# Quantised ffn weight in a buffer of its own, ScalarE's order of the last two head groups, and an earlier, narrower k/v product

### What does this kernel compute?

```python
x = x + L0_xattn(_layernorm(x), ctx, mask, pos_bias, ln_weight, w_q, w_k, w_v, w_out)
x = x + L0_ffn(_layernorm(x), weight)
x = x + L1_xattn(_layernorm(x), ctx, ctx, Wq, Wk, Wv, Wo)
x = x + L1_ffn(_layernorm(x), lora_A, lora_B, W, bias, lora_weights)

def L0_xattn(hidden, kv, mask, pos_bias, ln_weight, w_q, w_k, w_v, w_out):   # 32 heads of 128
    xn = rmsnorm(hidden) * ln_weight
    q, k, v = xn @ w_q.T, kv @ w_k.T, kv @ w_v.T
    p = softmax(where(mask, q @ k.T + pos_bias, -inf))
    return hidden + (where(mask, p, 0) @ v) @ w_out.T

def L0_ffn(act, weight):                                    # weight 512x512
    w_scale = max(abs(weight), axis=-1) / 127;  w_q = round(weight / w_scale)
    a_scale = max(abs(act), axis=-1) / 127;     x_q = round(act / a_scale)
    return ((x_q @ w_q.T) * (a_scale * w_scale.T)).astype(float16)

def L1_xattn(query, key, value, Wq, Wk, Wv, Wo):            # 32 heads of 16, 8 kv heads
    q, k, v = query @ Wq, key @ Wk, value @ Wv              # Wk, Wv are 512x128
    return softmax(q @ repeat(k).T * 16 ** -0.5) @ repeat(v) @ Wo

def L1_ffn(x, lora_A, lora_B, W, bias, lora_weights):
    return x @ W.T + bias + sum_n(2 * lora_weights[n] * (x @ lora_A[n].T) @ lora_B[n].T)
```

### What does the change do?

The ffn weight leaves the piece list and is loaded into a buffer `spare` of 128x2048, behind o of group 4, with a semaphore of its own. The LoRA matrices, the broadcast bias and `wsb` are quarters of that same buffer; their loads are issued behind wq1's and wait for `w_rounded`. VectorE takes the ffn scales in group 5 and scales and rounds in group 6. ScalarE copies `wkv` behind the last exponentials (not ahead of group 6's attention copy) and `wq1` behind the k/v results (not ahead of the last probabilities). The k/v product uses each k column once (256 columns, packed when the high and low parts are made, in two instructions each) and stands ahead of the last out projection; ScalarE duplicates k when it copies the result. The row of weight scales is broadcast by TensorE from `wscale` itself, without GpSimd's diagonal products. The transposes of group 7's probabilities follow group 6's out projection and no longer stand inside it.

```diff
 HV = HD1 + 1
 KVC = 3 * P
+KVN = 2 * P
 SCALE1 = float(HD1) ** -0.5
...
 N_RAW = 5
 N_SPLIT = 6
+FFN_LOAD = 4
...
 for _g in range(G):
     PIECES += [(m, _g + 2) for m in "kqv" if _g + 2 < G]
-    PIECES += ([("ffn", 0)] if _g == G - 5 else []) + [("o", _g)]
+    PIECES += [("o", _g)]
 PIECES += [("wkv", 0), ("wq1", 0), ("wo1", 0), ("w1", 0)]
 L0_PIECES = [p for p in PIECES if p[0] in "qkvo"]
-SPLIT_PIECES = [p for p in PIECES if p[0] != "ffn"]
+SPLIT_PIECES = PIECES
...
         ffn8 = sb("ffn8", [P, DC, D], BF16)
         ffnT = sb("ffnT", [P, DC, D], BF16)
-        lora_down, lora_up = sb("lora_down", [P, D], F32), sb("lora_up", [P, D], F32)
+        spare = sb("spare", [P, WC], F32)
+        lora_down, lora_up, row_b, wsb = [spare[:, i * D:(i + 1) * D] for i in range(4)]
         lora_weight = sb("lora_weight", [P, 1], F32)
-        row_b = sb("row_b", [P, D], F32)
         wscale, winv = sb("wscale", [P, DC], F32), sb("winv", [P, DC], F32)
-        wsb = sb("wsb", [P, D], F32)
         ident, identb = sb("ident", [P, P], F32), sb("identb", [P, P], BF16)
-        ones = sb("ones", [P, P], F32)
         mhalf = sb("mhalf", [P, 1], F32)
...
         def lo_ready(piece):
-            return (w_rounded, 1) if piece[0] == "ffn" else place(lo_sem, lo_on, piece)
+            return place(lo_sem, lo_on, piece)
...
         def part(piece, i):
-            cols = DC * KVC if piece[0] == "wkv" else WC
+            cols = DC * KVN if piece[0] == "wkv" else WC
             return ring[SPLIT_PIECES.index(piece) % N_SPLIT][i][:, 0:cols]
+
+        def k_columns(tile, n):
+
+            step = (n - P) // 2
+            return tile.rearrange("p (c n) -> p c n", c=DC)[:, :, 0:2 * step]\
+                .rearrange("p c (j n) -> p c j n", j=2)[:, :, :, 0:HALF]
+
+        def v_columns(tile, n):
+
+            return tile.rearrange("p (c n) -> p c n", c=DC)[:, :, n - P:n]
+
+        KV_CUTS = (k_columns, v_columns)
...
                     sp.wait_ge(*lo_ready(PIECES[i - N_RAW]))
                 src = (w0[L0_PIECES.index(piece)] if piece[0] in "qkvo" else
-                       {"wkv": wkv, "ffn": ffn_w, "wq1": wq1, "wo1": wo1, "w1": w1T}[piece[0]])
+                       {"wkv": wkv, "wq1": wq1, "wo1": wo1, "w1": w1T}[piece[0]])
                 sp.dma_start(source(piece), src).then_inc(raw_in[i % N_RAW], 16)
...
             sp.dma_start(craw[:, :, :], ctxT).then_inc(c_in, 16)
             load(("k", 0))
-            sp.dma_start(row_b[:, :], lnw.partition_broadcast(P)).then_inc(lnw_in, 16)
+            sp.dma_start(row_b, lnw.partition_broadcast(P)).then_inc(lnw_in, 16)
             load(("v", 0))
...
                 if piece == ("o", G - 3):
                     load_bias(G - 1)
-                if piece == ("o", G - 1):
-                    sp.dma_start(lora_down[:, :], lora_a).then_inc(lora_in, 16)
-                    sp.dma_start(lora_up[:, :], lora_b).then_inc(lora_in, 16)
+                if piece == ("o", FFN_LOAD):
+                    sp.wait_ge(xn_done, 1)
+                    sp.dma_start(spare[:, :], ffn_w).then_inc(ffn_in, 16)
+                if piece == ("wq1", 0):
+                    sp.wait_ge(w_rounded, 1)
+                    sp.dma_start(lora_down, lora_a).then_inc(lora_in, 16)
+                    sp.dma_start(lora_up, lora_b).then_inc(lora_in, 16)
                     sp.dma_start(lora_weight[:, :], lora_w).then_inc(loraw_in, 16)
-
-                    sp.wait_ge(xn_done, 1)
-                    sp.dma_start(row_b[:, :], bias1.partition_broadcast(P)).then_inc(bias_in, 16)
+                    sp.dma_start(row_b, bias1.partition_broadcast(P)).then_inc(bias_in, 16)
             for e in range(2):
...
                 if piece[0] != "w1":
                     pool.wait_ge(*hi_ready(piece))
-                src, n = source(piece), (KVC if piece[0] == "wkv" else GC)
+                if piece[0] == "wkv":
+                    for cut in KV_CUTS:
+                        ins = pool.tensor_tensor(cut(part(piece, 1), KVN), cut(source(piece), KVC),
+                                                 cut(part(piece, 0), KVN).bitcast(F32), ALU.subtract)
+                    ins.then_inc(lo_sem["pool"], 1)
+                    return
+                src, n = source(piece), GC
                 for c in range(DC):
...
                 add_mask(g)
-            pool.wait_ge(wscale_done, 1)
-            pool.wait_ge(c_lo, 1)
-            for c in range(DC):
-                pool.tensor_tensor(wsdiag[:, c * P:(c + 1) * P], ident[:, :],
-                                   wscale[:, c:c + 1].to_broadcast([P, P]), ALU.mult).then_inc(diag_done, 1)
             lo(("wkv", 0))
...
                 if slot_free(piece):
                     act.wait_ge(*slot_free(piece))
+                if piece[0] == "wkv":
+                    act.activation(k_columns(part(piece, 0), KVN), k_columns(source(piece), KVC), ACT.Copy)
+                    copy(v_columns(part(piece, 0), KVN), v_columns(source(piece), KVC), hi_sem["act"])
+                    return
                 copy(part(piece, 0), source(piece), hi_sem["act"])
...
                 else:
                     hi(("o", G - 1))
-            hi(("wkv", 0))
             attn_hi(G - 2)
             exps(G - 1)
+            hi(("wkv", 0))
+            evac_probs(G - 1)
+            act.wait_ge(wsb_t, 1)
+            act.wait_ge(w_rounded, 1)
+            copy(wsb, pS[:, :], wsb_out)
+            attn_hi(G - 1)
+            act.wait_ge(kv_done, 1)
+            copy(k1sb.rearrange("p (r j n) -> p r j n", r=2, j=2),
+                 pK[:, 0:P].rearrange("p (r n) -> p r n", r=2).unsqueeze(2).to_broadcast([P, 2, 2, HALF]), k1_out)
+            copy(v1[:, :, 0:HD1], pK[:, P:KVN].rearrange("p (g d) -> p g d", g=KVH), v1_out)
             hi(("wq1", 0))
-            evac_probs(G - 1)
-            attn_hi(G - 1)
-            act.wait_ge(wsb_t, 1)
-            copy(wsb[:, :], pS[:, :], wsb_out)
             for i in range(2):
                 evac_ffnT(i)
-            act.wait_ge(kv_done, 1)
-            copy(k1sb, pK[:, 0:2 * P], k1_out)
-            copy(v1[:, :, 0:HD1], pK[:, 2 * P:KVC].rearrange("p (g d) -> p g d", g=KVH), v1_out)
             act.wait_ge(k1t_done, 1)
...
             output(G - 3, meanwhile=lambda: scores(G - 1))
             attend(G - 2)
-            output(G - 2, meanwhile=lambda: transpose_probs(G - 1))
-            attend(G - 1)
-
-            pe.wait_ge(ones_set, 1)
-            pe.wait_ge(diag_done, DC)
+            output(G - 2)
+            transpose_probs(G - 1)
+
+            pe.wait_ge(wscale_done, 1)
             pe.wait_ge(biased, G)
             for c in range(DC):
-                mm = pe.matmul(pS[:, c * P:(c + 1) * P], ones[:, :], wsdiag[:, c * P:(c + 1) * P], start=True, stop=True)
+                mm = pe.matmul(pS[:, c * P:(c + 1) * P], wscale[:, c:c + 1].to_broadcast([P, P]), ident[:, :],
+                               start=True, stop=True)
             mm.then_inc(wsb_t, 1)
+            attend(G - 1)
+
+            pe.wait_ge(k_out, G)
+            pe.wait_ge(*hi_ready(("wkv", 0)))
+            pe.wait_ge(*lo_ready(("wkv", 0)))
+            product(pK[:, 0:KVN], cT, weights(("wkv", 0)), kv_done)
             output(G - 1)
...
                 ffn_transpose(c)
-            pe.wait_ge(k_out, G)
-            pe.wait_ge(*hi_ready(("wkv", 0)))
-            pe.wait_ge(*lo_ready(("wkv", 0)))
-            product(pK[:, 0:KVC], cT, weights(("wkv", 0)), kv_done)
             pe.wait_ge(qT_out, G)
...
                 sub_hi(aT[g % 2][1][:, :, :], pA[:, :].rearrange("p (u n) -> p u n", u=GH), aT[g % 2][0][:, :, :], a_lo)
-            ffn_raw = source(("ffn", 0)).rearrange("p (c n) -> p c n", c=DC)
+            ffn_raw = spare[:, :].rearrange("p (c n) -> p c n", c=DC)
             def ffn_scales():
-                dve.wait_ge(*landed(("ffn", 0)))
+                dve.wait_ge(ffn_in, 16)
                 for c in range(DC):
...
                 bias_and_max(g)
                 attn_lo(g - 1)
+                split(("v", g + 1))
+                normalise(g)
+                split(("o", g - 1))
                 if g == G - 3:
+                    ffn_scales()
+                if g == G - 2:
                     scale_ffn()
                     round_ffn()
-                split(("v", g + 1))
-                normalise(g)
-                if g == G - 4:
-                    ffn_scales()
-                split(("o", g - 1))
                 if g < G - 2:
...
             dve.wait_ge(bias_in, 16)
-            link(dve.tensor_tensor(y[:, :], pY[:, :], row_b[:, :], ALU.add))
+            link(dve.tensor_tensor(y[:, :], pY[:, :], row_b, ALU.add))
             dve.wait_ge(rs_done, 4)
```

More of the change, by code:

```diff
@@ L142, in build_program @@
         x2sum, x2mean = [sb(n, [P, 1], F32) for n in ("x2sum", "x2mean")]
-        wsdiag = craw[:, :, :].rearrange("p c n -> p (c n)")
         xqT = PT[:, :].bitcast(BF16)[:, 0:D]
@@ L173, in build_program @@
```

(13 more changed lines are left out.)

### Where does the old version spend its time?

The page is one execution under the profiler, slowest core; times in us unless marked ns, Lnnn a source line. Parts: engine busy times, 40 slices in busy tenths (PEclk is TensorE's granted clock), DMA queues, the critical chain, the costliest instruction groups (busy, mean ns, idle before and its releaser), DMA issues.

```text
span 195.4 us, 2476 instructions; the slowest of 8 cores (189.9 to 195.4 us)
## 1 busy us (share of the span) xinstructions
PE 168.6 (86%) x889; PEld 134.4 (69%) x889; DVE 141.8 (73%) x162; ACT 126.1 (65%) x212; POOL 55.8 (29%) x53
## 2 busy tenths in 40 slices
PE   6739999899999999999998189997059999899994
PEld 2237768687788888888885068785048856599954
DVE  0457466889999898899999067996037679887562
ACT  2244777999879979969680484994093462789120
POOL 2700412003003006002400020195069829737010
PEclk9975999999999999999999859999658999999999
DMA  5989999999999999999404999998993000000001
GB/s 149 222 275 358 330 332 334 332 305 307 315 303 350 340 328 338 319 345 334 166 0 122 268 295 309 359 306 117 280 364 161 0 0 5 0 0 3 0 0 55
DMA packets 7932, 42.64 MB, mean 218 GB/s; under 512 B 1136, under 2 KB 1392, under 8 KB 3312
## 3 DMA queue, kind: packets, MB, share of 16 engines
q1 hardware_dynamic: 7920, 42.49, 68.7%
HBM read 42.22 MB, written 0.26 MB: 217 GB/s over the span
## 4 chain that ended last, share of the span: by engine, by line
PE 43%; DMA 21%; DVE 19%; ACT 9%; issue 4%; SPq 1%; DVEq 0%; ACTq 0%
DMA raw<-in_wkv 10%; DVE w_lo L867 9%; PE pK L556 7%; DMA raw<-in_w 7%; PE pY L556 7%; DMA row_b<-in_lnw 5%; ACT w_hi L383 5%; PE pV L556 4%; PE pQ L556 4%; PE pX L797 2%; PE pX L579 2%; ACT Pr L418 2%; PE pY L821 1%; PE pS L600 1%; PE pA L615 1%
## 5 line engine op out<-in xcount | busy, mean ns | idle before, releaser
L867 DVE TENSOR_TENSOR w_lo<-raw,w_hi 128x2048 fp32r<-128x2048 f32 x32 | 77.2, 2428 | 17.1 <-ACT w_hi L383 17.0
L383 ACT ACTIVATE w_hi<-raw 128x2048 fp32r<-128x2048 f32 (+2 forms) x39 | 69.0, 1780 | 24.3 <-DMA raw<-in_w 16.9
L346 POOL TENSOR_TENSOR pb<-pb,mb 128x512 f32<-128x512 f32 x8 | 17.4, 2172 | 101.3 <-DMA pb<-in_pos_bias 101.3
L338 POOL TENSOR_TENSOR w_lo<-raw,w_hi 128x512 fp32r<-128x512 f32 (+1 forms) x16 | 21.7, 1379 | 14.1 <-ACT w_hi L383 14.1
L418 ACT ACTIVATE Pr<-S,nmax 128x128 f32<-128x128 f32 x32 | 12.4, 394 | 4.9 <-DVE nmax L923 4.9
L556 PE MATMUL pY<-w_hi,aT_hi 128*128 128x512 f32 x16 | 6.4, 539 | 8.5 <-ACT aT_hi L383 8.5
L556 PE MATMUL pK<-w_hi,cT_hi 128*128 128x512 f32 (+1 forms) x36 | 11.2, 436 | 0.0
L556 PE MATMUL pK<-w_lo,cT_hi 128*128 128x512 f32 (+1 forms) x36 | 10.4, 415 | 0.2 <-DVE w_lo L867 0.2
L556 PE MATMUL pK<-w_hi,cT_lo 128*128 128x512 f32 (+1 forms) x36 | 10.3, 411 | 0.0
L556 PE MATMUL pV<-w_lo,cT_hi 128*128 128x512 f32 x32 | 8.9, 399 | 1.5 <-DVE w_lo L867 1.5
L556 PEld LDWEIGHTS pY<-w_hi,aT_hi 128*128 128x128 f32 x16 | 3.7, 258 | 9.2 <-ACT w_hi L383 8.7
(11 more groups left out here) (258 smaller groups left out, 356.3 us busy)
## 6 DMA issues: line engine op xcount, KB each, us to landing
raw<-in_w SPq DMA_DIRECT2D x32, 1024.0 KB, 11.2
pb<-in_pos_bias SPq DMA_DIRECT2D x8, 256.0 KB, 10.8
raw<-in_ffn_w SPq DMA_DIRECT2D x1, 1024.0 KB, 10.9
raw<-in_wq SPq DMA_DIRECT2D x1, 1024.0 KB, 17.9
raw<-in_wo SPq DMA_DIRECT2D x1, 1024.0 KB, 16.2
raw<-in_w1T SPq DMA_DIRECT2D x1, 1024.0 KB, 16.3
raw<-in_wkv SPq DMA_DIRECT2D x1, 768.0 KB, 18.9
y<-in_x SPq DMA_DIRECT2D x1, 256.0 KB, 3.7
```

The source lines that it names most:

```text
L338: ins = pool.tensor_tensor(part(piece, 1)[:, c * n:(c + 1) * n], src[:, c * n:(c + 1) * n], part(piece, 0)[:, c * n:(c + 1) * n].bitcast(F ...
L346: pool.tensor_tensor(bias, bias, mb[:, :].unsqueeze(1).to_broadcast([P, GH, P]), ALU.add)\
L383: act.activation(dst, src, ACT.Copy).then_inc(said, 1)
L867: dve.tensor_tensor(dst, src, hi.bitcast(F32), ALU.subtract).then_inc(said, 1)
```

### How long did it take before?

| | before |
|---|---|
| time, median of 3 runs | 196.51 us (195.93 to 197.48) |
| profiled execution, own time | 197.2 us |
| its span on the slowest core | 195.4 us (cores 189.9 to 195.4) |
| TensorE matmuls busy | 168.6 us (86%) |
| VectorE busy | 141.8 us (73%) |
| ScalarE busy | 126.1 us (65%) |
| GpSimd busy | 55.8 us (29%) |
| loads from HBM | 42.22 MB; the queue busy 68.7% of 16 engines' span |
| ScalarE rounding copies (`w_hi` and other tiles, L383) | 39, mean 1780 ns |
| VectorE low parts (`w_lo`, L867) | 32, mean 2428 ns |

### What did the forecast say?

TensorE was taken to set the pace but for two holes. Closing them gives 11 to 15 us, minus 4.5 lost leaves 6.5 to 10.5; with the upper end taken, the forecast was 186.0 us, range 182.0 to 190.5.

### Faster or slower?

The edit saved 4.2% of the run time.

The kernel takes 188.51 us (median of 4 runs, 187.83 to 188.94) where it took 196.51; the ratio of after to before is 0.9583, with a 95% interval of 0.9524 to 0.9643, that is 8.2 us less (0.0417 x 196.51). The profiled execution took 188.94 us, with a span of 187.0 us on its slowest core, core 6. The times of the experiments are those of runs in which neither die was disturbed; in the others one die showed a clock of about 0.84.

A forecast was written before the change was run, and what follows sets the result against it.

The forecast's parts named there:

- The first hole: TensorE's wait before group 6's query transposes: loads wait until the ffn weight is rounded; its own buffer saves 5 to 8 us.
- The second hole: TensorE's 8.49 us idle before group 6's out projection, laid to ScalarE's wkv copy order; new order gives 6 to 7 us.
- The GpSimd loss: Ahead of the quantising: GpSimd starts wq1's low half late, with the layernorm's power behind it; 3.5 us lost.
- a clock that falls: Around the last layernorm TensorE idles and its clock falls; perhaps 1 us more lost.
- the upper end: Top of the summed gain of 6.5 to 10.5 us, taken since both holes are plain waits.
- The way named as strongest against it: Loads limited by bandwidth, not slots: holes stay, only the GpSimd loss is left, 200 us; no chance of its own given.

### Why the total came within the range, and which step of the prediction failed

The main cause of the gain is the ffn weight's own buffer. With that weight put back into the ring of raw slots, with its scaling and rounding at their old places on VectorE, and all the rest of the change kept, the kernel took 196.3 us (194.9 to 197.1), a ratio of 1.0028 to before: 4.45% of before, 8.7 us, hang on this part, as much as the whole change brings (8.2 us). Two other parts nearly cancel: the later issue of the small loads won 5.7 us in the kernel before, and ScalarE's new order lost 6.5 us in the changed kernel.

**The first hole: right, a little undersized.** The prediction read that SyncE's next load waited until VectorE had rounded the ffn weight, and priced the hole at 5 to 8 us. The wait ahead of group 6's query transposes, 5.33 us (3.9 to 6.3 over the cores), is gone on every core, the stretch from group 5's scores to group 6's attention is 7.3 us shorter on the profiled cores, and the run with the weight back in the ring, where the wait is back too (3.9 to 6.0 us), lost 8.7.

**The second hole: the failed step.** This is TensorE's wait ahead of group 6's out projection. The prediction said that it came from ScalarE's order, priced the closing at 6 to 7 us, and gave as the reason that the copy of group 6's attention stood behind the copy of wkv, which stood 7.31 us for its load. That the copy stood there is so, but the order only handed the wait on; its cause was that wkv landed late, behind the two LoRA matrices, the LoRA weights and the broadcast bias. With nothing but these loads issued behind wq1's, and ScalarE's order untouched, the kernel before became 5.7 us faster (ratio 0.971), wkv landed 12.4 us after its issue and not 18.9, and TensorE's wait ahead of that out projection fell from 8.49 to 1.87 us. With the old order put back into the changed kernel no hole came back; it became 6.5 us faster (ratio 0.9252). And the new order alone made the kernel before 4 to 8 us slower (201.3 and 203.7 us beside 195.5 to 196.9). The prediction did not count the move of the small loads at all, so that its 6 to 7 us, close to the 5.7 us of that move, are a right size for a wrong reason. The Trainium skill, page "DMA: Bandwidth & Descriptors", section "Queues, rings and completion order", says that each DMA engine takes a ring's descriptors in order; the trace agrees, with wkv's 18.9 us behind the small loads and 12.4 ahead of them.

**The GpSimd loss: right, and only half of what the new order costs.** The prediction counted 3.5 us because wq1's copy now stands behind the k/v product and GpSimd makes its low part ahead of the layernorm's power, and 1 us for a clock that falls. VectorE does wait 2.67 us for GpSimd, from the end of the k/v product to the quantising it takes 9.0 us (138.46 to 147.46) where 9.5 were counted, and putting that copy alone back gave 3.0 us. What was missed is the wkv copy: it stands behind the last exponentials, so GpSimd's part of it ends late and TensorE waits 2.13 us ahead of the k/v product. Putting that back as well gave another 3.5 us. Over the eight cores, group 6's attention and the quantised transposes lie 21.1 to 24.2 us apart before and 21.0 to 22.8 after; they lie 17.6 to 19.1 apart with wq1's copy put back and 15.2 to 15.6 with both. What the closed second hole won, the new order had nearly lost again.

**The clock.** TensorE stood 4.51 us ahead of the quantised transposes, and in the 9 us behind it the granted clock was 0.73, a mix of the levels 1.2 and 2.4 GHz, where before it was 1.00. That stretch took 1.5 us longer. Over the eight cores the wait is 3.9 to 4.9 us and the clock 0.68 to 0.85; before, the profile shows no such wait, and the clock is 1.00 on all of them. The GpSimd wait was not all of the cause: with wq1's copy put back, and with both of ScalarE's copies put back, TensorE still stood 1.87 or 1.88 us there on every core, and the clock behind it was 0.81 on six cores and 1.00 on two. The timeline before shows what had filled that time, the k/v product, which the change moved ahead of the out projection (core 3):

```profile
154.91 0.94 PE L556 MATMUL pK<-w_hi,cT_hi 128*128 128x384 f32 x4
...
157.94 0.38 PE L711 MATMUL pT<-ident,S 128*128 128x128 f32 x2
```

So this move has a cost of its own, which the prediction did not count. It is read from the traces; no run moved the product back by itself.

**The sum.** The prediction took the upper end, 10.5 us, and 8.2 were measured. That the total came within the range is in part luck: the first hole was worth 8.7 us and not 5 to 8, the order that should have won 6 to 7 us lost 6.5, where a loss of 4.5 was counted, and a move of loads that was not counted won 5.7. Weight buffer 8.7, small loads 5.7, ScalarE's order -6.5 make 7.9 us; the terms come from different bases (the loads from the kernel before, the other two from the kernel after), so that they close to 0.3 us is support and no proof. The narrower and earlier k/v product, the scale row's broadcast by TensorE and the transposes' new place were not run by themselves.

**The way named as strongest against it,** that bandwidth and not slots limits the loads, did not come about: the loads ran on at 300 to 360 GB/s up to 120 us, while TensorE was busy for 59.6 of the 60 us from 50 to 110 us. The loads are no longer far from setting the pace, though: in that time the DMA engines' busy share is 0.99 to 1.01, and the weight loads make up 23% of the chain of work that ended last, 7% before.

### What carries over to other kernels?

When an engine waits for a load and others wait behind it, ask first why the load is late: what stands ahead of it in the queue, and what holds the slot that it goes to. Before moving the waiting instruction back in its engine's order, ask what it feeds; here it fed GpSimd, and the order cost 6.5 us while two changes of the loads alone, the ffn weight's buffer and the small loads behind the large ones, carried the gain. Before moving work out of a place where an engine would wait, as the k/v product here, ask what will fill that time. A tile that is held for long work does not belong in a short ring that feeds the pacing engine.

### What did the runs show of the hardware?

Loads of 0.79 MB in all (two LoRA matrices and the broadcast bias of 256 KB each, LoRA weights of 0.5 KB) brought the rate from 342 to 97 GB/s before, and to 73 GB/s in one stretch after, with the DMA engines still 0.72 to 0.97 busy. In the kernel before with only these loads issued later, the rate in the same stretch (132.5 to 135 us) was 352 GB/s, and it fell only behind wkv, to 116 GB/s (140 to 142.5 us).

```profile
127.50:130.00 2.50, 1.69 (x8) 1.08 (x7) 1.35 (x3) 1.67 (x9) 0.00 (x0) 1.00 0.75 99
130.00:132.50 2.50, 2.50 (x18) 2.00 (x17) 2.46 (x3) 1.62 (x3) 1.40 (x1) 1.00 0.97 73
```

These are windows of the kernel after, where the small loads come behind wq1 and nobody waits for them yet.

GpSimd's two parts of wkv took 4.42 us in the changed kernel, where VectorE ran a low part of 128x2048 from 130.89 to 133.18 us, and 2.62 us with the old order of ScalarE, where such a low part ended at 127.30 us, 0.24 us into GpSimd's work, and VectorE's two-input instructions behind it took one input from PSUM. Over the eight cores it is 4.42 or 4.43 us, and 2.5 to 3.1. The Trainium skill, page "SBUF — State Buffer", section "Who interferes with whom", says that a VectorE instruction with two SBUF inputs contends with a GpSimd instruction that reads SBUF; the trace agrees, since the 1.80 us more are close to the 1.84 us by which the overlap is longer (2.08 and 0.24 us).
